# Row transposes moved to the ends of groups of sums, with VectorE's adding-up of far steps at the same places

## The edit

Every set of transposes keeps its earliest place as before (with k = 13 and up two steps earlier in the chunks behind the first), but from step 42 of the first chunk on, and everywhere in the others, it is put off to the next end of a group of sums, or to the next of steps 8, 12 and 16 ahead of which a piece of a layer runs, if no other set of that chunk stands there and its rows are needed no sooner than 8 steps later. VectorE adds up a far step at each end of a group where rows are turned, and at others where more than 11 steps have gone by since the last.

```diff
+def _transposes():
+    at = {}
+    for c in range(CHUNKS):
+        if c == 0:
+            first = [k * (k - 1) // 2 + k // 4 for k in range(KP)]
+            wanted = [(0, 0, 0), (0, 0, 1)] + [(first[k] + max(0, k - 2), 0, k + 1) for k in range(1, 9)]
+            wanted += [(42 + 8 * (k - 10), 0, k) for k in range(10, KP)]
+        else:
+            wanted = [(4 + 5 * (k - TWICE) if k < 13 else 30 + 8 * (k - 13), c, k) for k in range(TWICE, KP)]
+        if c + 1 < CHUNKS:
+            wanted += [(126 + 8 * k if c == 0 else 100 + 10 * k, c + 1, k) for k in range(TWICE)]
+        ends = sorted({due(c, end - 1) for _, end in GROUPS} | set(LAYER_AT if c else ()))
+        for n, tc, tk in wanted:
+            free = [e for e in ends if e >= n and (c, e) not in at]
+            needed = NEAR_AT[tc][min(r for r in range(NR) if tk in STEPS[r])] if tc == c else NS
+            if (c > 0 or n >= 42) and free[0] <= needed - 8:
+                n = free[0]
+            at.setdefault((c, n), []).append((tc, tk))
+    return at
+
+TURNED = _transposes()
+
+def transposes_before(c, n):
+    return TURNED.get((c, n), [])
...
-    for _first, _end in GROUPS[1::2]:
-        _n = due(_c, _end - 1)
+    _at = 0
+    for _n in sorted({due(_c, _end - 1) for _, _end in GROUPS} & set(range(NS))):
         _made = [_b for _b in range(NB) if FAR_AT[_c][_b] <= _n - 2 and (_c, _b) not in VECTOR_AT]
-        if _made and FAR_AT[_c][_made[-1]] > _n - 6:
-            VECTOR_AT[_c, _made[-1]] = _n
+        if (TURNED.get((_c, _n)) or _n > _at + 11) and _made and FAR_AT[_c][_made[-1]] > _n - 6:
+            VECTOR_AT[_c, _made[-1]] = _at = _n
...
-def transposes_before(c, n):
-    out = []
-    if c == 0:
-        first = [k * (k - 1) // 2 + k // 4 for k in range(KP)]
-        if n == 0:
-            out += [(0, 0), (0, 1)]
-        for k in range(1, 9):
-            if n == first[k] + max(0, k - 2):
-                out.append((0, k + 1))
-        out += [(0, k) for k in range(10, KP) if n == 42 + 8 * (k - 10)]
-    else:
-        out += [(c, k) for k in range(TWICE, KP) if n == (4 + 5 * (k - TWICE) if k < 13 else 32 + 8 * (k - 13))]
-    if c + 1 < CHUNKS:
-        out += [(c + 1, k) for k in range(TWICE) if n == (126 + 8 * k if c == 0 else 100 + 10 * k)]
-    return out
```

More of the change, by code:

```diff
@@ L97, with q_place @@
 GROUPS = [(first, min(first + GROUP, NR)) for first in range(0, NR, GROUP)]
+def q_place(c, k):
+    return c % 2 * TWICE + k if k < TWICE else TWICE + k
+TURN_AT, LAYER_AT = 4, (8, 12, 16)
+def _transposes():
[20 more added lines that the diff above has]
+    return TURNED.get((c, n), [])
 VECTOR_AT = {}
@@ L125 @@
         SCALAR_ADDED[_c, _b] = SCALAR_ADDED.get(_last, 0) + (not _v)
-def q_place(c, k):
-    return c % 2 * TWICE + k if k < TWICE else TWICE + k
-def transposes_before(c, n):
-    out = []
-    if c == 0:
-        first = [k * (k - 1) // 2 + k // 4 for k in range(KP)]
-        if n == 0:
-            out += [(0, 0), (0, 1)]
-        for k in range(1, 9):
-            if n == first[k] + max(0, k - 2):
-                out.append((0, k + 1))
-        out += [(0, k) for k in range(10, KP) if n == 42 + 8 * (k - 10)]
-    else:
-        out += [(c, k) for k in range(TWICE, KP) if n == (4 + 5 * (k - TWICE) if k < 13 else 32 + 8 * (k - 13))]
-    if c + 1 < CHUNKS:
-        out += [(c + 1, k) for k in range(TWICE) if n == (126 + 8 * k if c == 0 else 100 + 10 * k)]
-    return out
 SLOT_OF, TURN_SLOT, PIECE_SLOT, FREED = {}, {}, {}, []
-TURN_AT, LAYER_AT = 4, (8, 12, 16)
 def _slots():
```

## The program it belongs to

```
e = stack([tbl_f[ids[:, f]] for f in range(40)], axis=1)        # 2048 x 40 x 64
p, q = e[:, rowidx], e[:, colidx]                                # all pairs i < j, 780
z = einsum('bie,fie,bif->bi', p, param, q)                       # param 64 x 780 x 64
h = concatenate([z, dense_ctx], axis=1)                          # 2048 x 796
h = maximum(h @ W_top1 + b_top1, 0)                              # 512
h = maximum(h @ W_top2 + b_top2, 0)                              # 256
y = h @ W_top3
```

## Where the time went without the edit

| what | value |
|---|---|
| median of 3 runs | 1257.35 us (1256.76 to 1259.05) |
| profiled execution | 1258.27 us, span 1256.5 us |
| TensorE busy | 1182.4 us (94%) |
| VectorE busy | 996.7 us (79%), 91 of its instructions are reductions of far steps |
| ScalarE busy | 763.5 us (61%) |
| GpSimd busy | 604.7 us (48%) |
| granted TensorE clock | 0.995 of full speed |

### Profiler output for the unedited kernel

One profiled execution on the slowest core, in us unless ns is written; L12 is line 12 of the kernel. 1 busy time (PEld: TensorE's weight loads), 2 busy tenths in 40 slices (PEclk: granted clock), 3 DMA queues, 4 the chain that ended last, 5 costly groups with the idle time before them and its releaser, 6 DMA issues.

```text
span 1256.5 us, 20582 instructions
## 1 busy us (share of the span) xinstructions
PE 1182.4 (94%) x6000; PEld 411.1 (33%) x6000; DVE 996.7 (79%) x874; ACT 763.5 (61%) x5493; POOL 604.7 (48%) x646
## 2 busy tenths in 40 slices
PE   0577999999999999999999999999999999999998
PEld 0222333333333333333333333333334333333333
DVE  0299999998827999999945999999971999999970
ACT  0101985545712898988622598989821489888841
POOL 7777777777726777525224777715422620000000
PEclk9889999999999999999999999999999999999999
DMA  7122333232312333212211333322211221111000
GB/s 218 26 68 60 78 78 78 69 77 69 88 29 57 78 78 77 68 47 68 76 29 41 78 78 77 78 56 68 71 51 26 57 62 51 51 59 52 18 2 2
DMA packets 42944, 78.41 MB, mean 62 GB/s; under 512 B 15168, under 2 KB 15184, under 8 KB 42640
## 3 DMA queue, kind: packets, MB, share of 16 engines
q1 hardware_dynamic: 22320, 56.08, 15.0%
q0 software_dynamic: 20480, 21.01, 8.4%
q10 hardware_dynamic: 32, 0.01, 0.0%
HBM read 76.65 MB, written 0.01 MB: 61 GB/s over the span
## 4 chain that ended last, share of the span: by engine, by line
PE 87%; POOL 4%; issue 4%; DVE 4%; DMA 1%; SPq 1%; ACT 0%; DVEq 0%
PE t_ps L555 36%; PE z_ps L581 18%; PE t_ps L569 17%; PE t_ps L618 7%; PE x_ps L532 3%; POOL near_rows L338 2%; PE t_ps L631 2%; DVE far_product L492 2%; POOL rows L342 2%; PE t_ps L548 1%; DVE product L477 1%; PE t_ps L556 1%; DVE zb L501 1%; SPq L297 1%; PE t_ps L570 0%
## 5 line engine op out<-in xcount | busy, mean ns | idle before, releaser
L477 DVE TENSOR_TENSOR product<-t_ps,q 128x1024 f32<-128x1024 f32 x504 | 597.6, 1217 | 135.5 <-PE t_ps L556 134.8
L381 ACT ACTIVATE far_product<-far_product 128x64 f32<-128x64 f32 x2640 | 631.9, 242 | 112.1 <-DVE far_product L492 110.3
L342 POOL DMA_INDIRECT rows<-tbl,ids_sb x512 | 483.1, 944 | 370.4 <-PE x_ps L532 220.4
L555 PE MATMUL t_ps<-q,w 64*128 64x512 f32 x1008 | 520.3, 620 | 11.7 <-DVE far_product L492 6.7
L556 PE MATMUL t_ps<-q,w 64*128 64x512 f32 x1008 | 521.9, 621 | 0.0
L381 ACT ACTIVATION_READ_ACCUMULATOR far_product<-far_product 128x1 f32 x2640 | 497.0, 188 | 0.0
L492 DVE TENSOR_TENSOR far_product<-t_ps,near_rows 128x1024 f32<-128x1024 f32 x256 | 310.9, 1215 | 78.3 <-PE t_ps L570 78.3
L569 PE MATMUL t_ps<-wf,q 64*128 64x512 f32 x512 | 273.8, 616 | 7.3 <-DVE far_product L492 3.7
L570 PE MATMUL t_ps<-wf,q 64*128 64x512 f32 x512 | 274.5, 618 | 0.0
L555 PEld LDWEIGHTS t_ps<-q,w 64*128 64x128 f32 x1008 | 166.9, 187 | 305.4 <-issue 162.9
L581 PE MATMUL z_ps<-product,ones 128*32 128x512 f32 x2096 | 254.8, 599 | 0.0
(11 more groups left out here) (39 smaller groups left out, 304.8 us busy)
## 6 DMA issues: line engine op xcount, KB each, us to landing
w<-w_steps SPq DMA_DIRECT2D x68, 512.0 KB, 3.6
wf<-w_far SPq DMA_DIRECT2D x64, 256.0 KB
rows<-tbl,ids_sb POOLq DMA_INDIRECT x512
near_rows<-tbl,ids_sb POOLq DMA_INDIRECT x128
w_sb<-w SPq DMA_DIRECT2D x1, 1792.0 KB, 12.2
z_pack<-h SPq DMA_DIRECT2D x48, 8.0 KB
z_pack<-dense_t SPq DMA_DIRECT2D x4, 128.0 KB, 7.3
w_sb<-w SPq DMA_DIRECT2D x1, 512.0 KB, 12.5
```

The lines of the kernel that those rows point to most:

```text
L342: nc.gpsimd.indirect_dma_start(rows[:, s, t, h * E:(h + 1) * E], None, tables[f], bass.IndirectOffsetOnAxis(idx, axis=0)).then_inc(rows_in ...
L381: last = nc.scalar.activation(products[:, j, :], products[:, j, :], ACT.Copy, accum_out=sums[:, j:j + 1])
L477: nc.vector.tensor_tensor(product[:, count % R_SLOTS, :, :], t_ps[:, SLOT_OF[c, n] % T_SLOTS, :, :], by, ALU.mult)\
L555: nc.tensor.matmul(out[:, 0, :], ws[0:64, :], x[0:64], start=True, stop=True)
```

## Expected

The prediction took TensorE to bound the kernel, VectorE close behind. Moving 58 sets saves 11.6 us at 0.20 each, about 2 us of it lost: 1257.3 - 10 = 1247 us, range 1239 to 1256.

## Timing with the edit

Change in run time: +0.93%.

The changed kernel takes 1269.43 us (1268.76 to 1269.48), against 1257.21 us for the kernel before: a ratio of 1.0093, 95% interval [1.0076, 1.0111]. The forecast was 1247 us.

What follows compares the result with a forecast made beforehand.

Steps and rivals of the forecast that it cites:

- TensorE bounds the kernel: Where the change acts, TensorE was taken as the bound: busy 297.03 of 300 us, against 246.66 for VectorE.
- 7.1 us for TensorE and 6.8 us for VectorE: In groups without transposes, most losing their reductions, VectorE's 6.8 us of work against 7.1 would no longer hold TensorE up.
- 58 x 0.20 = 11.6 us comes off TensorE's path: 58 sets of transposes moved behind sums would each save TensorE one 0.20 us return to matmuls of 64 rows.
- The reduction fills the dry spell but overfills it by some 0.3 us: Behind sums with transposes, an added reduction of 1.14 us would more than fill VectorE's wait, by some 0.3 us.
- The forecast of 8.0 us: VectorE's cost of a six-step group with sums, a set and a reduction: 7 x 1.14 us, against TensorE's 7.7.
- 10 to 15 more reductions: VectorE would get this many added reductions, each costing it 1.14 us.
- to be cancelled by groups that lose theirs: Groups without transposes losing most reductions would nearly offset VectorE's added ones, with about 2 us of the 11.6 lost.
- The other side, 1269 us: VectorE becomes the bound: late reductions cost 0.4 us in 58 groups, 23 us added, 11.6 saved; slower had chance 0.09.

## Review

### Why the prediction was wrong

**The main cause.** The transposes were moved to the one place in a group where VectorE is waiting for TensorE. When the sums begin, VectorE has about two products left, 2.1 us of work, or 3.3 us with a reduction. TensorE needs 1.85 us for the sums and 1.05 for the first step behind them, 2.9 us in all. With transposes of 0.59 us in between it needs 3.5 us. VectorE then runs dry for 0.28 us even with a reduction, and for 1.41 us without. It can't make that up: its work in a group of six steps with a reduction is 7 x 1.13 = 7.91 us, while TensorE's is 7.79. Such groups took 7.91 us without transposes and 8.31 us with transposes directly behind the sums. With only the transposes at their new places and all reductions as before, the kernel took 1270.33 us beside 1258.03 us for the kernel before: the whole loss. With the same transposes three steps further on, and the reductions of the changed kernel, it took 1254.03 us, 15.4 us less than the changed kernel's 1269.43 us and 4.0 less than the kernel before.

**"TensorE bounds the kernel" was the step that failed.** The prediction took it from 297.03 busy us in 300. In this trace a matmul's record lasts 0.59 us while the next one starts 0.43 us later, so a short wait leaves no gap, and busy time doesn't tell work from waiting. The sum of pieces does: in the kernel before, a group of six steps without transposes and reduction has 12 x 0.43 + 0.20 + 1.85 = 7.2 us of work for TensorE and took 7.79 us on the mean. The other 0.6 us were waits for VectorE to free a slot of `t_ps`, in the steps just before the sums. A saving on TensorE only counts if those waits don't grow by as much. The prediction worked out 7.1 us for TensorE and 6.8 us for VectorE in a group without transposes, and never held them against the time that such a group takes.

**"58 x 0.20 = 11.6 us comes off TensorE's path".** The forecast was that each set put behind sums saves one change back to matmuls of 64 rows. The count was right: 59 sets moved, and 66 of the 80 stand at an end of a group of sums instead of 13. The 0.20 us are real: the changed kernel's chain has one piece of 0.62 us behind sums and transposes together, where each had its own. The Trainium skill says in "TensorEngine Tiling (Array Packing)", Key Properties, that changing the tiling mode drains TensorE; the trace agrees, with 0.62 us instead of 0.42 for the first half step of 64 rows behind transposes or sums of 128 rows. For the change from sums to transposes, which differ only in the columns that they use (32 and 128), the trace shows no such price: sums take 1.85 us and a set 0.59, next to each other as well as apart, and here the measurement decides. But the saving turned into a wait. One group of six steps with a set in the changed kernel holds 7.79 us of work and 0.50 us of waits, 8.29 us in all; with the transposes three steps later it holds 7.98 us of work and no waits. The kernel that pays the 0.20 us again is the faster one. What the prediction left out is the other side of the move: the sets had been nearly free where they were. In the kernel before, groups with a set inside took 7.88 us and those without 7.79, both without a reduction.

**"The reduction fills the dry spell but overfills it by some 0.3 us".** This was about the time in which VectorE waits behind sums and transposes. A reduction underfilled it by 0.28 us: without one VectorE waited 1.41 us, with one 0.28. The forecast of 8.0 us for a group with sums, a set and a reduction was VectorE's work without any wait; such groups took 8.31 us.

**"10 to 15 more reductions", at 1.14 us of VectorE's time each, to be cancelled by groups that lose theirs.** There were 18 more, and they were nearly harmless. With the 109 reductions at their new places, and the transposes where they had been, the kernel took 1259.21 us beside 1258.03: 0.07 us for each added one, since VectorE's idle time ahead of its products fell by 18.5 us for 20.3 us of added work.

**The other side, 1269 us.** The prediction named a way to just this time: waits of 1.41 us left standing beside a reduction that comes too late, 23 us added and 11.6 saved. That VectorE would be the bound was right, but the agreement in time is in part luck. The waits were filled down to 0.28 us, the 11.6 us were not saved, and 0.4 us a group were lost all the same (8.31 against 7.91), because the transposes themselves, and not a reduction that comes too late, lay between VectorE and its next step. It was given a chance of 0.09, on the belief that TensorE was the bound.

### What to carry to other kernels

Where two engines have nearly the same work and pass it on through a few slots, a filler for one of them belongs where that engine has run ahead and would wait for a slot, not directly behind a long stretch in which the other has been starved. Look for the place in the chain of waits: pieces longer than the usual ones (here 0.67 instead of 0.42 us) that don't stand behind another kind of matmul mark it, whatever the busy share says. Joining two interruptions saves 0.20 us of TensorE's time here, and makes one of 2.4 us; with the 1.05 us of the next step it outlasts the 3.3 us of work that VectorE has left. Work out that backlog first.

### What the runs showed that I had not expected

- A matmul engine shown as busy for 297.03 of 300 us had on the mean over half a microsecond of waiting in a group of six steps of 7.79 us, without transposes and reduction.
- A set of transposes of 0.59 us cost 0.53 us a group at one place (8.32 against 7.79) and 0.09 us at another (7.88 against 7.79), a few steps away in the same kernel. With a reduction in the group it was 0.40 us at the first (8.31 against 7.91, in the changed kernel).
- Turning each set one step behind the sums gave back 2.9 us against the changed kernel, three steps 15.4 us. Whether two steps would do, and how a different number of slots would shift this, was not tried. The three slots of two banks each take eight banks together with `z_ps` and `x_ps`. The Trainium skill gives PSUM eight banks per partition, in "PSUM — Partial Sum Buffer", Specifications (TRN2); no run here tested that number.
- Taking 66.7 us of work from ScalarE (763.5 to 696.8) and giving it to VectorE as 18 reductions moved the time by 1.2 us.
